# Reordered work at the two ends of a two-layer attention and feed-forward kernel

## The edit

At the head, the transposes of pair 0 go ahead of the first key group, one key group and one query group come before the first score products, and two score units come before the second query group; of the moments of pairs 1 to 3, only pair 1's stays ahead of the score products, and the other two go into the first two dense rounds. GpSimd computes only the inverse root of pair 1 before its fills, and those of pairs 2 and 3 after them. At the tail, `inverse1` of (3, 0) goes from the end of slot 30 to slot 29, ahead of a head pair's division; the gate and up products, gating and weighting of tile 5 go from slot 31 to after the last head pair, the products ahead of `w1` and VectorE's part behind it, and the transposes of that tile (`ht`) go behind the normalisation and the pass-through.

```diff
--- before.py
+++ after.py
@@ -148,20 +148,19 @@
 
     step("moments", (0, 0))
     step("norm", (0, 0))
-    for b in range(1, B):
-        step("moments", (0, b))
     warm(3)
-    for i in range(2):
-        small("k0", (0, i), "a", everything)
     small("xt0", (0,), "a", everything)
+    small("k0", (0, 0), "a", everything)
+    small("q0", (0, 0), "v", everything)
+    small("k0", (0, 1), "a", everything)
+    step("moments", (0, 1))
+    two("a0", (0, 0), "v", everything)
+    two("a0", (0, 1), "v", everything)
     warm(2)
-    for i in range(2):
-        small("q0", (0, i), "v", everything)
-    two("a0", (0, 0), "v", everything)
+    small("q0", (0, 1), "v", everything)
     step("norm", (0, 1))
-    for u in range(1, 3):
-        two("a0", (0, u), "v", everything)
     small("k0", (1, 0), "a", everything)
+    two("a0", (0, 2), "v", everything)
     warm(2)
     small("xt0", (1,), "a", everything)
     two("a0", (0, 3), "v", everything)
@@ -177,8 +176,8 @@
             units.append(("s0", (b, u), (at, at + 1), "a"))
 
     dense = {
-        (0, 0): [("v0", (0,), "a"), ("k0", (1, 1), "a")],
-        (0, 1): [("q0", (1, 1), "a"), ("t0", (0, 1), "v"), ("kd", (), "a"), ("norm", (0, 2), "")],
+        (0, 0): [("v0", (0,), "a"), ("k0", (1, 1), "a"), ("moments", (0, 2), "")],
+        (0, 1): [("q0", (1, 1), "a"), ("t0", (0, 1), "v"), ("kd", (), "a"), ("norm", (0, 2), ""), ("moments", (0, 3), "")],
         (0, 2): [("bv0", (), "v"), ("xt0", (2,), "a"), ("v0", (1,), "a"), ("qd", (2,), "a"), ("norm", (0, 3), "")],
         (0, 3): [("xt0", (3,), "a"), ("t0", (1, 2), "v"), ("qd", (3,), "a")],
         (1, 0): [("v1", (4, 0), "a")],
@@ -304,7 +303,7 @@
 
     ends = {5: [("inverse1", (0, 0), "")], 9: [("inverse1", (0, 1), "")], 14: [("inverse1", (1, 0), "")],
             17: [("inverse1", (1, 1), "")], 21: [("inverse1", (2, 0), "")], 23: [("inverse1", (2, 1), "")],
-            29: [("route", (2, 0), "")], 30: [("inverse1", (3, 0), "")], 31: [*scales(3, 0, 1)]}
+            29: [("route", (2, 0), "")], 31: [*scales(3, 0, 1)]}
     at_slot(8, *scales(0, 0, 1))
     at_slot(12, *scales(0, 2, 3))
     at_slot(13, ("w1", (0,), "v"))
@@ -322,9 +321,10 @@
     at_slot(26, ("w1", (2,), "v"), ("route", (1, 0), ""))
     at_slot(27, ("norm", (3, 2), ""), ("route", (1, 1), ""), part("gates", 1), *gate_up(2), ("weigh", (2,), ""))
     at_slot(28, ("xt3", (2,), "a"), ("relu", (1,), "A"), *gate_up(3), ("weigh", (3,), ""), ("ht", (2,), "a"))
-    at_slot(29, ("rt", (2,), "a"), ("shift", (2,), "A"), part("pass", 1), ("ht", (3,), "a"), ("f3", (2,), "v"))
+    at_slot(29, ("rt", (2,), "a"), ("shift", (2,), "A"), part("pass", 1), ("ht", (3,), "a"), ("f3", (2,), "v"),
+            ("inverse1", (3, 0), ""))
     at_slot(30, ("route", (2, 1), ""), part("gates", 2), *gate_up(4), ("weigh", (4,), ""), ("f3", (3,), "v"))
-    at_slot(31, ("relu", (2,), "A"), *gate_up(5), ("weigh", (5,), ""), ("ht", (4,), "a"))
+    at_slot(31, ("relu", (2,), "A"), ("ht", (4,), "a"))
 
     def nothing_ahead(n):
 
@@ -361,9 +361,11 @@
             small("qk" if fb > 1 else "q1", (fb, fc), "a", spare)
         place(ends.get(n, []), spare)
     after(B * pairs - 1)
+    t = NT - 2 * TB
+    small("gu", (t + 1,), "av", (2, 3, 4, 5))
     small("w1", (B - 1,), "v", narrow1[::2])
-    t = NT - 2 * TB
-    place([("ht", (t + 1,), "a"), ("norm", (3, B - 1), ""), part("pass", B - 2)], everything)
+    place([("swish", (t + 1,), ""), ("weigh", (t + 1,), ""), ("norm", (3, B - 1), ""), part("pass", B - 2),
+           ("ht", (t + 1,), "a")], everything)
     warm(2)
     place([("xt3", (B - 1,), "a"), ("f3", (t,), "v"), ("rt", (B - 1,), "a"), ("route", (B - 1, 0), ""),
            ("route", (B - 1, 1), ""), ("f3", (t + 1,), "v")], everything)
@@ -666,6 +668,8 @@
                 return mm
 
             def transposes(layer, o, b):
+                if not layer:
+                    pe.wait_ge(sem("early_loaded"), 16)
                 pe.wait_ge(sem("xn_ready"), layer * B + b + 1)
                 for t in range(TB):
                     mm = nc.tensor.transpose(bank(o, slice(t * P, (t + 1) * P)), xn[:, b * TB + t, :], ident)
@@ -968,11 +972,14 @@
                                 pk("wd")[:, c * D:(c + 1) * D], start=False, stop=(c == 1))
                 return mm
 
+            merged = [kind for kind, *_ in units].index("m1")
+            first_wide = next(key[0] for kind, key, *_ in units[merged:] if kind == "warm")
+
             def warm(o, n):
 
                 if n == 0:
                     pe.wait_ge(sem("warm_cleared"), 1)
-                if n == 12:
+                if n == first_wide:
                     pe.wait_ge(sem("gwide_ready"), 1)
                 return matmul(bank(o), gwide[:, 0, :], gwide[:, :, :].rearrange("p b n -> p (b n)"))
 
@@ -1239,9 +1246,8 @@
             pool.wait_ge(sem("xn_ready"), 1)
             nc.gpsimd.memset(v0[:, :, :, :].rearrange("p t h e -> p (t h e)"), 1.0).then_inc(sem("v0_ones"), 1)
             pool.wait_ge(sem("v0_ones"), 1)
-            for b in range(1, B):
-                inverse_root(0, b)
-            pool.wait_ge(sem("rstd_ready"), B)
+            inverse_root(0, 1)
+            pool.wait_ge(sem("rstd_ready"), 2)
             nc.gpsimd.memset(q0_sb[:, 2:4, :, :].rearrange("p b g s -> p (b g s)"), 0.0).then_inc(
                 sem("rest_filled"), 1)
             pool.wait_ge(sem("bias0_loaded"), 2 * SETS * 16)
@@ -1264,6 +1270,9 @@
                 sem("nm_part1_cleared"), 1)
             pool.wait_ge(sem("rows_loaded"), 16)
             nc.gpsimd.tensor_scalar(half_bias[:, :], row("rb"), 0.5, None, ALU.add).then_inc(sem("half_bias_ready"), 1)
+            for b in range(2, B):
+                inverse_root(0, b)
+            pool.wait_ge(sem("rstd_ready"), B)
 
             def add_bias(layer, b, key):
 
```

## The program it belongs to

```python
x = x + xattn0(layernorm(x), ctx, ctx)      # 16 heads of 8: softmax(q k / sqrt(8)) v, output projection
x = x + ffn0(layernorm(x))                  # weights merged per sequence: W + sum_e g[b, e] T[e]; gelu
x = x + xattn1(layernorm(x), ctx, ctx)      # 16 heads of 64, 128 memory keys added, output projection
x = x + moe(layernorm(x))                   # sigmoid router, top 2 of 8; 4 experts silu(x Wg) * (x Wu) Wd,
                                            # 4 pass-through experts; plus a 4-tap causal convolution
```

## Baseline

| what | value |
|---|---|
| median of 3 runs | 366.5 us (365.76 to 368.1) |
| the profiled execution | 364.71 us, span 361.7 us |
| TensorE busy, span | 331.0 us (92%) |
| VectorE busy, span | 213.0 us (59%) |
| GpSimd busy, span | 131.8 us (36%) |
| head, 0 to 12 us | TensorE 10.70, VectorE 4.69, GpSimd 9.12 us |
| 12 to 20 us | TensorE 7.66, VectorE 6.95, GpSimd 6.58 us |
| tail, 324 to 339 us | TensorE 14.30, VectorE 13.46 us, granted clock 1.00 |
| 339 to 346 us | TensorE 3.98, VectorE 3.39 us, granted clock 0.76 |
| 346 to 362 us | TensorE 11.10, VectorE 8.89 us, granted clock 1.00 |

### One profiled run, no edit

The page is one execution under the profiler, slowest core; times in us unless marked ns, Lnnn a source line. Parts: engine busy times, 40 slices in busy tenths (PEclk is TensorE's granted clock), DMA queues, the critical chain, the costliest instruction groups (busy, mean ns, idle before and its releaser), DMA issues.

```text
span 361.7 us, 7395 instructions
## 1 busy us (share of the span) xinstructions
PE 331.0 (92%) x2792; PEld 209.5 (58%) x2792; DVE 213.0 (59%) x401; ACT 171.8 (47%) x296; POOL 131.8 (36%) x162
## 2 busy tenths in 40 slices
PE   8989888899999997998999999999978899999686
PEld 4555545455558894554555555755436567455564
DVE  2987787854044345786445646455864864449664
ACT  4246556568842133335555555357533425544013
POOL 7812110101010003142555686365434566764020
PEclk9999999999999999999999999999999999999989
DMA  5896200020200000010002020020100200000200
GB/s 166 354 421 214 69 4 3 2 60 0 60 1 2 2 0 2 2 58 2 2 1 61 3 59 2 2 60 5 61 0 3 61 3 29 1 3 3 88 7 22
DMA packets 14113, 17.13 MB, mean 47 GB/s; under 512 B 3840, under 2 KB 12416, under 8 KB 13440
## 3 DMA queue, kind: packets, MB, share of 16 engines
q1 hardware_dynamic: 14080, 16.67, 13.6%
HBM read 15.50 MB, written 1.11 MB: 46 GB/s over the span
## 4 chain that ended last, share of the span: by engine, by line
PE 73%; DVE 18%; issue 4%; DMA 1%; POOL 1%; ACT 1%; SPq 1%; DVEq 0%; POOLq 0%; ACTq 0%
PE psum L649 71%; DVE nm L1476 5%; DVE neg_max L1551 3%; DVE rden L1497 1%; DVE xn L1378 1%; DVE rden L1578 1%; PE psum L671 1%; DVE stats L1366 1%; POOL rstd L1233 1%; DMA r_q<-inverse_rows 1%; DVE r_q L1396 1%; ACT r_p L1139 1%; DVE r_q L1400 1%; SPq L637 1%; DVE x_sb L1542 0%
## 5 line engine op out<-in xcount | busy, mean ns | idle before, releaser
L1551 DVE TENSOR_REDUCE neg_max<-psum 128x2 f32<-128x768 f32 x64 | 60.1, 956 | 43.7 <-PE psum L649 43.5
L1139 ACT ACTIVATE r_p<-psum 128x1536 f32<-128x1536 f32 x32 | 46.4, 1452 | 45.6 <-PE psum L649 45.5
L649 PE MATMUL psum<-r_p,r_v 128*32 128x256 f32 (+1 forms) x512 | 50.9, 387 | 0.0
L1232 POOL TENSOR_SCALAR veps<-mv 128x2 f32<-128x2 f32 x16 | 3.7, 229 | 121.3 <-DVE mv L1369 121.1
L649 PE MATMUL psum<-r_q,r_ko 64*128 64x256 f32 x384 | 46.8, 376 | 0.0
L1476 DVE TENSOR_REDUCE nm<-psum 128x2 f32<-128x512 f32 x64 | 39.6, 685 | 8.3 <-PE psum L649 8.1
L1332 POOL TENSOR_TENSOR late_sb<-r_p 128x512 f32<-128x512 f32 x21 | 27.3, 1299 | 42.9 <-ACT r_p L1139 33.6
L1072 ACT ACTIVATE r_p<-psum 128x1024 f32<-128x1024 f32 x32 | 31.0, 1021 | 17.2 <-PE psum L649 17.2
L649 PEld LDWEIGHTS psum<-r_q,r_ko 64*128 64x128 f32 x384 | 34.2, 187 | 6.9
L649 PEld LDWEIGHTS psum<-r_p,r_v 128*32 128x32 f32 (+1 forms) x512 | 22.7, 122 | 22.4 <-issue 10.5
L649 PE MATMUL psum<-r_ko 32*128 32x256 f32 (+1 forms) x384 | 27.0, 351 | 3.9 <-issue 3.2
(11 more groups left out here) (164 smaller groups left out, 539.3 us busy)
## 6 DMA issues: line engine op xcount, KB each, us to landing
r_q<-in_tw SPq DMA_DIRECT2D x4, 1024.0 KB, 16.2
r_q<-inverse_rows SPq DMA_DIRECT2D x24, 128.0 KB, 3.0
late_sb<-in_late SPq DMA_DIRECT2D x1, 1484.0 KB, 10.7
r_ko<-in_mem_k SPq DMA_DIRECT2D x4, 256.0 KB, 3.9
rows_sb<-in_rows SPq DMA_DIRECT2D x1, 836.0 KB, 7.0
r_w<-in_wv SPq DMA_DIRECT2D x1, 512.0 KB, 11.5
r_w<-in_wk SPq DMA_DIRECT2D x1, 512.0 KB, 15.2
r_w<-in_wq SPq DMA_DIRECT2D x1, 512.0 KB, 19.6
```

The costliest lines, as they stand in the source:

```text
L649: return nc.tensor.matmul(o, w, m, start=start, stop=stop, skip_group_check=True)
L1139: nc.scalar.activation(p1[:, at:at + 2].rearrange("p n k s -> p n (k s)"), scores1, ACT.Exp, scale=float(DK1) ** -0.5).then_inc(sem("s1_re ...
L1232: then(nc.gpsimd.tensor_scalar(veps[:, t], mv[:, t, 1], EPS, None, ALU.add))
L1551: signal(nc.vector.tensor_reduce(neg_max1[:, b % 2, qt, :, c], psum[:, o:o + 2, 0:keys], AX.X, ALU.max, negate=True), kind)
```

## Measured

New time over old: 0.9947, so faster.

The changed kernel took 364.81 us (median of 20 runs, 361.56 to 366.58) beside 366.28 us for the kernel before (20 runs, 364.24 to 370.56). The ratio, which is taken from the fast runs alone and so need not equal the quotient of the medians (0.9960), is 0.9947, 95% interval 0.9922 to 0.9972. By the ratio that is about 1.9 us less (0.0053 of 366.28), half of the forecast 3.8; by the medians it is 1.5. The profiled execution of the changed kernel was one of its long ones (366.58 us, span 363.3), that of the kernel before one of the short ones (364.71 us, span 361.7).

The account below looks back on a forecast made before the run. In head and tail, one engine's order, not its amount of work, was taken to set the end. Head -1.5 us and tail -2.3 us sum to -3.8 us, 366.5 to 362.7 us, 8 in 10 between 360.8 and 364.8.

Parts of the forecast that it names:

- Tail, the gain: Up to the output projection: earlier inverse is free, scaling follows sooner, projection ends near 342.3 us, not 346.47: -4.2 us.
- Tail, the price: Behind the projection: tile 5's transposes hold the warm-up, last transposes start 5.1 us after it instead of 3.2: +1.9 us.
- Head, -1.5 us: Kernel start: first score reduction about 2.4 us earlier, first maxima's addition at about 17.2 us instead of 18.90: -1.5 us.
- Everything between should shift along: Between head and tail: all is chained work and should move earlier with the head; no separate size given.
- The postponed statistics: Two statistics of 0.75 us each fall into rounds where VectorE idled 0.66 and 0.94 us; charged 0.2 us.

## Review

### Why the forecast of 362.7 us had the right sign and about twice the size

**Main cause of the outcome.** The measured gain, about 1.9 us of 366.3 (ratio 0.9947, interval 0.9922 to 0.9972), is a gain of the tail, and most of what the tail won was given back inside it. In the traces the way from the fifth head pair's division to the sum after the output projection shrank from 22.21 to 18.10 us, and the way from there to the last sum grew from 12.92 to 15.94: 4.1 us won and 3.0 given back. The tail's edits alone gave a ratio of 0.9975 (0.9953 to 0.9997). The head's edits alone gave 1.0022 (0.9993 to 1.0052): no gain. The median of 364.81 us lies at the upper end of the forecast's range (360.8 to 364.8), and it owes that to the tail; the 1.5 us forecast for the head weren't there.

**Tail, the gain: right.** The forecast was that an inverse taken earlier is free, that the scaling then no longer waits for its rows, and that the projection, at full clock, comes 4.2 us earlier. Measured: 4.11 us. The scaling starts 12.76 us after the fifth head pair's division instead of 17.30, 4.54 us sooner: its wait of 3.12 us is gone, and the seventh pair's division starts 1.34 us sooner (10.63 us after the fifth pair's instead of 11.97), since tile 5's gating, which the other edit postponed, and the inverse itself (0.33 us) no longer stand ahead of it on VectorE. The forecast's times hold this second part without naming it: its 337.3 us for the scaling lie ahead of the 338.46 at which the seventh pair's output was ready before. No run has one of the two edits alone. The projection's 32 passes took 3.73 us at a granted clock of 1.00, where the last 20 had taken 4.13 us at a clock of 0.76 and partly waiting for the last pair's division; what the clock alone cost there is not shown.

**Tail, the price: right cause, too small.** The forecast charged 1.9 us because tile 5's transposes, which wait for its weighting, stand ahead of the warm-up. Measured: 3.02 us; the last transposes came 5.84 us after the projection's sum, not 5.1, where it had been 3.18. The wait itself was foreseen; what was left out is that TensorE, idle for 2.76 us, mostly comes out of it at the lower of its two levels, 1.2 GHz: the four warm-up passes took 3.09 us instead of 1.98 before, the transposes behind them 0.63 instead of 0.41, and the granted clock from 346 to 355 us was 0.81. In the five traces with this order the way from the sum to the end was 15.92 to 16.09 us four times, and 14.39 once, where the clock stayed at 1.00 (with the head's two warm-ups removed and the copy held back). There the order cost 1.47 us (14.39 against 12.92); the other half is thus the clock. With those transposes moved behind the last normalised tile's, and nothing else changed, the kernel took 362.46 us (ratio 0.9908, 0.9876 to 0.9941), and the way from the projection's sum to the end was 13.06 us. By the ratios that is 1.4 us less than the whole change, in intervals that overlap a little; against the tail's edits alone, with those transposes ahead of the warm-up, the intervals are apart. The Trainium skill, page "TensorE: Matmul & The Clock Gate", section "What's actually happening", says that activity releases the throttle and the throttled state is the default; the trace agrees, since the four passes took 1.88 us where they followed the projection at once. They took 1.88 us after the idle time of 2.75 us in the fifth trace too, so what decides it isn't shown.

**Head, -1.5 us: wrong.** The first step held: with the transposes ahead of the keys the first reduction came at 9.15 to 10.33 us instead of 11.84, as the forecast's 9.4 had it. The step that failed is the next one, that seven further reductions, one bias addition and a normalisation would bring the first maxima's addition to 17.2 us. From the first reduction to the addition it was 9.72 us in three traces of the new head with unchanged warm-ups, against 7.06 before and 7.8 in the forecast; the 2.66 us more ate the whole lead, and the addition came at 18.87 to 20.04 us, 18.90 before. Two things make it up:

- The maxima's transposes wait behind four warm-up passes, which in turn wait for a query group that depends on the second transposes. The last reduction ends at 18.24 us, the transposes start at 19.62. With this one warm-up left out the distance fell by 1.22 us, and the kernel took 363.18 us (ratio 0.9924, 0.9895 to 0.9954).
- The normalisation now starts just behind GpSimd's copy and stands until the copy has ended: copy 13.61 to 15.50 us, normalisation 13.72 to 15.83. The forecast had reckoned with the 1.51 us seen before, not with a whole copy. With the copy held back and both warm-ups ahead of the second transposes and the maxima's transposes left out, it took 0.59 us, and the distance was 7.08 us. The Trainium skill, page "SBUF — State Buffer", section "SBUF: two separate sides", describes the port pair that VectorE and GpSimd share as an exclusive lock for the whole instruction; 2.11 against 0.59 us agrees. In that kernel the reductions, which read PSUM, ran beside the copy (14.15 to 16.04 us) and took their usual 2.48 us for four.

Moving the warm-up behind the transposes instead of dropping it changed nothing (0.9949): the addition came 1.2 us earlier, and then the next scores waited for the same passes. An earlier addition counts only if the scores behind it come earlier too.

**"Everything between should shift along": wrong as well.** The forecast took an earlier addition to move all that follows. With the head repaired, that is with the copy held back and both warm-ups left out, the kernel took 364.30 us (ratio 0.9921, 0.9888 to 0.9954), about 1 us under the whole change by the ratios, in overlapping intervals, and in its trace the lead doesn't arrive. Keys and queries of the last two sequences are written to memory and read back in a new layout: the keys' write was issued at 29.61 us before, and at 27.78 with the head repaired, and the reading back was issued at 33.57 and at 33.46. Between the two the DMA engines are busy with the loads of the weights: their share of busy time is 1.00 and 1.01 from 25 to 30 us, and 0.14 and 0.08 from 32 to 33. The score products of the third sequence, the first to need this, began at 42.87 us before and at 42.80 with the repaired head, there after a wait of 1.82 us for the transfer. So of a lead of 1.83 us at the addition (17.07 instead of 18.90) 0.07 us was left. No run took this transfer out of the way; that it absorbs the lead is read from one trace. In the trace with only one warm-up removed the lead of 1.25 us went another way: TensorE had a granted clock of 0.50 from 39 to 42 us, 32 products took 2.98 us instead of 1.93, and the third sequence's score products began at 43.12 right behind them, with no wait for the transfer; whether the transfer would have held them as well is not shown.

**The postponed statistics: cheaper than forecast.** They were charged 0.2 us. From the addition to the fourth pair of exponentials it is 18.85 us before and 18.86 after: they cost nothing, lying in VectorE's idle time.

**What stays open.** The head's and the tail's ratios alone multiply to 0.9997, while the whole change measured 0.9947; the intervals leave room for most of that, but no run shows where the rest lies. By the medians nothing is missing: 364.58 us with the tail's edits alone, 364.81 with the whole change. One thing blurs all these times: the way from the fourth to the sixth pair of exponentials took between 9.76 and 13.38 us in eight traces, with the old head as with the new. Part of that is the wait for the transfer just named (1.1 us in a trace with the old head), part is a low clock (0.66 from 40 to 45 us in the changed kernel's trace, 1.00 in that of the kernel before); what decides whether the clock falls there is not shown. A second such place lies far from any edit: from the sixth pair to the fifth division of the last sequence it took 276.51 to 276.54 us in four traces, and 277.95 to 278.14 in three others, in which the granted clock was 0.83 to 0.85 from 260 to 270 us (one with the old head, one with the old tail). That the removed warm-up's ratio of 0.9924 lies 0.8 us under the whole change's may be chance: the intervals overlap, and in its trace the lead was gone by the sixth pair (48.04 us, 47.78 before). The same holds for the repaired head.

### What to carry to other kernels

When work is pulled into a wait, look at what then stands in front of each engine's next instruction, and charge an idle TensorE for the wait and, as a risk, for slower passes behind it (here in four traces of five): one tile's transposes ahead of a warm-up cost 3.0 of the 4.1 us won, and moving that one unit made the kernel 1.4 us shorter by the ratios, 2.35 by the medians. Follow a chain that starts earlier to the point that the next stage waits for: warm-up passes and another engine's fills keep their place in the order and turn into waits, and a transfer behind the loads of the weights need not land earlier because its data are ready earlier.

### What was not expected of the hardware

- The six warm-up passes at launch took 4.49, 4.58, 5.38, 5.43, 5.49 and 5.49 us in six traces of the new head, which starts its transposes only behind them; the first reduction came at 9.15, 9.15, 9.95, 9.99, 10.32 and 10.33 us with them. A chain that begins right behind a warm-up inherits this spread of about 1 us.
- After an idle time of 2.76 us the four warm-up passes took 2.77 to 3.40 us in four traces with this order, and 1.88 in a fifth: the same order has two prices (15.92 to 16.09 us to the end, and 14.39).
- A write of the keys that was issued earlier mostly took longer to land: 5.7 us where it was issued at 27.78, 3.9 at 29.61, 2.4 at 31.28. Until 30 us the DMA engines' share of busy time was near 1. One of eight traces falls out of line, with 5.0 us where it was issued at 29.64.
